# Another order of the calls on four engines in a pipelined four-layer block

## The diff under test

Every piece of a step now has a name and can be called alone. The loop over the steps is gone on TensorE, ScalarE, VectorE, GpSimd and the DMA-issuing engine, and each engine has a list of calls by step and name. On TensorE projections, own scores, values and the layers behind the attention stand between single score pairs, and some pieces of a step stand among those of the next. ScalarE, VectorE and GpSimd have new orders of their own. The pieces themselves, their waits and the sharing of the banks stay as they were, but for one product of GpSimd (`w1`, `w2` and their low parts are now four pieces), waits that moved with them, and the GpSimd wait for the adapter's rows, which now stands in `adapter_rows`. The order of the DMA issues of the SyncE queue is unchanged.

```diff
-        def steps(eng, step):
-            for t in range(-2, B - 1):
-                step(t, t % 2)
...
# TensorE, step -1 before
-                    own_keys()
-                    queries()
...
-                    keys_()
-                    own_scores()
...
-                    scores(0)
-                    scores(1)
...
-                    values("v", xs[odd], W["v"])
-                    scores(2)
-                    scores(3)
...
-                    values("vs", ss[odd], W["v"])
-                    scores(4)
-                    scores(5)
...
-                    keep_busy(5, M[2])
-                    scores(6)
-                    output_bias()
-                    scores(7)
-                    keep_busy(4, M[2])
# TensorE, the lists
-            step(B - 1, 1, without=("x2T", "x1T", "lin0", "lin1", "pT", "pool", "pool_rest",))
+            step(-2, 0)
+            step(-1, 1, "ks", "q", "scores0", "scores1")
+            step(-1, 1, "ss", "scores2")
+            step(-1, 1, "k", "scores3", "scores4")
+            step(-1, 1, "v", "scores5")
+            step(-1, 1, "vs", "bop")
+            step(-1, 1, "scores6")
+            step(-1, 1, "busy5", "busy4")
+            step(-1, 1, "scores7")
+            step(0, 0, "scores0", "scores1", "ks", "scores2", "scores3", "q", "k", "scores4")
+            step(0, 0, "fold_ad", "ss")
+            step(0, 0, "scores5", "fold_pT", "pv0", "scores6", "scores7", "v", "vs")
+            step(0, 0, "fold_pool")
+            step(1, 1, "scores0", "scores1", "pv1", "fold_h")
+            step(1, 1, "ks", "scores2", "scores3", "num0", "q")
+            step(1, 1, "num1", "k", "scores4", "scores5", "ss", "pv0", "scores6")
+            step(1, 1, "aT", "v")
+            step(1, 1, "scores7", "wo", "vs")
+            step(2, 0, "scores0")
+            step(1, 1, "x1T")
+            step(2, 0, "ks")
+            step(2, 0, "pv1")
+            step(2, 0, "scores1", "h", "scores2", "scores3", "num0", "num1", "ad", "scores4", "scores5", "pv0")
+            step(2, 0, "aT")
+            step(2, 0, "ss", "scores6", "scores7", "x2T")
+            step(2, 0, "wo", "v", "x1T")
+            step(B - 1, 1, "scores0")
+            step(2, 0, "lin0")
+            step(2, 0, "vs")
+            step(B - 1, 1, "scores1", "scores2")
+            step(2, 0, "lin1")
+            step(B - 1, 1, "pv1", "scores3")
+            step(B - 1, 1, "h", "num0", "num1", "scores4")
+            step(B - 1, 1, "ad", "scores5")
+            step(B - 1, 1, "srep", "scores6")
+            step(B - 1, 1, "aT", "pv0", "scores7", "wo", "x2T", "x1T")
             step(B, 0, "pv1")
-            step(B - 1, 1, "x2T")
-            step(B - 1, 1, "x1T")
             step(B - 1, 1, "lin0")
-            step(B, 0, "num")
+            step(B, 0, "num0", "num1")
             step(B, 0, "h")
+            step(B - 1, 1, "lin1")
             last("aT", 0, 2)
-            step(B - 1, 1, "lin1")
             last("aT", 1)
...
# ScalarE, its start
+            step(-1, 1, "w_v", "qf")
+            step(-1, 1, "w_o", "kf", "put")
+            step(-1, 1, "vself")
+            step(-1, 1, "v")
+            step(0, 0, "shi")
+            step(-1, 1, "raw")
...
# VectorE, step -1 before
-                    products()
-                    split("v")
-                    split("o")
-                    for c in range(NC2):
-                        nc.vector.tensor_copy(bvb[:, c, :], bcol[:, 8 + c:9 + c].to_broadcast([P, P])).then_inc(sem("bvb"), 1)
-                    unit(0)
-                    unit(1)
-                    own_negated()
-                    for u in range(2, 8):
-                        unit(u)
-                    maxima(0, t + 1, odd)
-                    maxima_turn(0, t + 1, odd)
...
# VectorE, its start and the last batch's start
+            step(-1, 1, "w_v")
+            step(-1, 1, "prod", "unit0", "unit1", "unit2", "unit3", "unit4", "unit5", "unit6", "unit7")
+            step(-1, 1, "nself", "maxima0", "turn0")
+            step(-1, 1, "bvb", "unit8", "unit9", "unit10", "unit11", "unit12", "unit13", "bop")
+            step(-1, 1, "unit14", "unit15", "maxima1")
+            step(-1, 1, "w_o")
...
-            step(B - 1, 1, "x1")
-            step(B - 1, 1, "x2f")
-            step(B - 1, 1, "x1Tlo")
-            step(B - 1, 1, "x2Tlo")
...
+            step(B - 1, 1, "masked", "x1")
+            step(B - 1, 1, "x2f", "x2Tlo", "x1Tlo")
             step(B - 1, 1, "x3a")
...
# GpSimd, step 2 and on
+            step(2, 0, "hlo", "lwlo")
+            step(2, 0, "att", "rstd", "w1", "w1lo")
+            step(2, 0, "w2")
+            step(2, 0, "xb", "x2Tlo", "w2lo", "x1b2")
+            step(2, 0, "tv", "linear_split1")
+            step(B - 1, 1, "xb")
+            step(2, 0, "linear_split2")
+            step(2, 0, "adapter2", "adapter3")
+            step(B - 1, 1, "rstd", "tv", "x1b2")
+            step(B - 1, 1, "w1", "w2", "w2lo")
+            step(B - 1, 1, "w1lo")
```

More of the change, by code:

```diff
@@ L310, in block4, with at_work, chosen @@
         block = ctx.enter_context(nc.Block())
[L313 to L318, removed]
+        def at_work(t):
+            return {n: 0 <= t + o < B for n, o in zip("ABCEFG", (2, 1, 0, -1, -2, -3))}
+        def chosen(on, only):
+            return (lambda stage, name: on[stage] and (not only or name in only)), (
+                lambda name: not only or name in only)
         def half(i):
@@ new lines, in step @@
+                    if want("q"):
+                        queries()
+                    if want("k"):
+                        pe.wait_ge(sem("kf"), 1)
+                        keys_()
+                    if want("ss"):
+                        own_scores()
+                    if want("scores0"):
+                        pe.wait_ge(sem("ones0"), 32)
+                        scores(0)
+                    if want("scores1"):
+                        scores(1)
+                    if want("v"):
+                        free("v")
+                        pe.wait_ge(sem("w_v"), 2)
+                        values("v", xs[odd], W["v"])
@@ new lines, in step @@
+                    if want("scores2"):
+                        scores(2)
+                    if want("scores3"):
+                        scores(3)
+                    if want("vs"):
+                        free("vs")
+                        values("vs", ss[odd], W["v"])
+                    if want("scores4"):
+                        scores(4)
+                    if want("scores5"):
+                        scores(5)
+                    if want("busy5"):
+                        pe.wait_ge(sem("vself"), 1)
+                        keep_busy(5, M[2])
@@ L762, in step @@
+                    if want("scores6"):
+                        scores(6)
+                    if want("bop"):
+                        output_bias()
+                    if want("scores7"):
+                        scores(7)
+                    if want("busy4"):
+                        keep_busy(4, M[2])
                     return
                 if t == 0:
-                    pe.wait_ge(sem("ones1"), 32)
+                    if want("scores0"):
+                        pe.wait_ge(sem("ones1"), 32)
@@ L1250, in step, with late_masks @@
                 if t == 1:
-                    identity_and_gate(3)
+                    if want("eye3"):
+                        identity_and_gate(3)
                 if t == 2:
-                    linear_split(1)
-                    linear_split(2)
-            steps(pool, step)
-            step(B - 1, 1)
+                    if want("linear_split1"):
+                        linear_split(1)
+                    if want("linear_split2"):
+                        linear_split(2)
+            def late_masks():
+                pool.wait_ge(sem("pv_done"), done(B - 1, 2))
+                for b in range(1, B):
+                    mask_rows(b)
@@ L1277, in last @@
                                             ALU.pow).then_inc(sem("rstd"), 1)
+            step(-2, 0)
+            step(-1, 1, "ssplit", "xsplit", "q_low", "khi", "ones1")
+            step(-1, 1, "stack_k", "linear0")
+            step(-1, 1, "natural0")
+            step(0, 0, "ssplit")
+            step(-1, 1, "natural1")
+            step(0, 0, "xsplit", "tv")
+            step(0, 0, "q_low")
+            step(0, 0, "natural2", "khi")
+            step(0, 0, "natural3")
+            step(1, 1, "ssplit")
+            step(0, 0, "linear1")
+            step(1, 1, "xsplit", "xb")
+            step(0, 0, "adapter0")
+            step(1, 1, "q_low", "khi")
+            step(1, 1, "att", "eye0")
+            step(0, 0, "mask0")
+            step(0, 0, "adapter1")
+            step(1, 1, "w1")
+            step(1, 1, "linear2", "w1lo")
+            step(1, 1, "w2", "w2lo", "linear3", "x1b2")
+            step(1, 1, "tv", "eye1", "eye2", "eye3")
+            step(2, 0, "hlo", "lwlo")
[9 more added lines that the diff above has]
```

(104 more changed lines are left out.)

660 lines of the change are left out of this document (403 added, 257 removed).

## What the kernel has to compute

```python
x = x + _L0_cond_ref(x, side, lens, Wq, bq, Wk, bk, Wv, bv, Wo, bo, b_prev, b_self)
x = x + _L1_cond_ref(x, lang, W1, b1, W2, b2, gamma, beta)
x = x + _L2_cond_ref(x, subject, weight, bias)
x = x + _L3_cond_ref(x, W1, b1, v, kind)
# L0: attention, 16 heads of 16; queries from side + b_self, keys from x + b_prev,
#     one more key and value of the token's own; weights = softmax(score / 4)
# L1: relu(h @ w1 + b1) @ w2 + b2, residual, layer norm with gamma and beta of the language
# L2: x @ W.T + b with the weight of the subject
# L3: scores = tanh(x @ W1 + b1) @ v; softmax over a mask of the kind; weighted sum / count
```

## Where the time went without the edit

| what | before |
|---|---|
| time, median of 3 runs (lowest to highest) | 157.79 us (156.89 to 158.57) |
| the profiled execution's own time | 156.82 us |
| its span on the slowest core (all cores) | 155.0 us (148.2 to 155.0) |
| TensorE busy | 136.5 us, 88% |
| VectorE busy | 108.1 us, 70% |
| GpSimd busy | 95.2 us, 61% |
| ScalarE busy | 84.6 us, 55% |
| mean granted TensorE clock, slowest core | 0.967 |

### Its profile

How to read it: one execution, slowest core, us unless ns; L and a number is a source line. 1 busy time by engine, 2 the same in 40 slices (tenths; PEclk the granted TensorE clock), 3 DMA queues, 4 the chain that set the end, 5 groups by cost and what they waited for, 6 DMA issues and landing times.

```text
span 155.0 us, 3518 instructions; the slowest of 8 cores (148.2 to 155.0 us)
## 1 busy us (share of the span) xinstructions
PE 136.5 (88%) x1177; PEld 113.6 (73%) x1177; DVE 108.1 (70%) x259; ACT 84.6 (55%) x185; POOL 95.2 (61%) x119
## 2 busy tenths in 40 slices
PE   6999799749998989999989999998982999879892
PEld 6999698538875768978967768966651988669671
DVE  5466989866588085697367987429617478698973
ACT  3437221027664296476756867597877066733650
POOL 8816099607695426499964549999699518361030
PEclk9999969986999999999999999999998699999999
DMA  4665536497632845332652000610020510002006
GB/s 140 162 244 174 183 130 212 70 362 247 198 137 56 313 189 171 133 126 84 143 196 64 6 1 1 192 53 2 4 68 0 153 51 6 0 0 68 0 6 203
DMA packets 12202, 17.63 MB, mean 114 GB/s; under 512 B 2272, under 2 KB 9384, under 8 KB 12184
## 3 DMA queue, kind: packets, MB, share of 16 engines
q1 hardware_dynamic: 10064, 11.15, 22.0%
q0 software_dynamic: 1616, 5.85, 12.7%
q10 hardware_dynamic: 504, 0.40, 0.9%
HBM read 9.91 MB, written 1.05 MB: 71 GB/s over the span
## 4 chain that ended last, share of the span: by engine, by line
PE 52%; DVE 16%; issue 10%; DMA 9%; ACT 8%; ACTq 1%; SPq 1%; DVEq 0%
PE M L481 9%; DMA xsin<-in_xsT 6%; PE ST L481 4%; PE PV L481 4%; PE ST L596 4%; PE PV L596 4%; DMA qst<-mT 3%; ACT pt L1324 3%; DVE mx L1718 3%; PE ST L615 3%; PE SN L596 2%; PE M L489 2%; PE SN L708 2%; PE SN L481 2%; PE M L646 1%
## 5 line engine op out<-in xcount | busy, mean ns | idle before, releaser
L1324 ACT ACTIVATE pt<-ST 128x512 f32<-128x512 f32 x26 | 14.6, 602 | 12.3 <-PE ST L615 12.2
L1718 DVE TENSOR_REDUCE mx<-SN 128x2 f32<-128x512 f32 x26 | 16.8, 680 | 3.3 <-PE SN L619 3.2
L1718 DVE TENSOR_REDUCE mx<-M 128x2 f32<-128x512 f32 x18 | 11.8, 684 | 2.1 <-PE M L619 2.1
L615 PE MATMUL ST<-qst,kst 64*128 64x256 f32 x52 | 9.4, 314 | 4.2 <-DMA qst<-mT 3.0
L1051 POOL TENSOR_TENSOR ss<-xsin,ss 128x512 fp32r<-128x512 f32 x3 | 3.8, 1282 | 14.0 <-ACT ss L1297 14.0
L1324 ACT ACTIVATE pt<-M 128x512 f32<-128x512 f32 x18 | 10.2, 600 | 2.8 <-PE M L615 2.1
L615 PEld LDWEIGHTS ST<-qst,kst 64*128 64x128 f32 x52 | 6.3, 185 | 7.0 <-issue 5.5
L1718 DVE TENSOR_REDUCE mx<-ST 128x2 f32<-128x512 f32 x14 | 9.3, 681 | 0.7 <-remote 0.7
L619 PE MATMUL SN<-kst,qst 63*128 63x256 f32 x52 | 9.5, 319 | 0.0
L481 PE MATMUL M<-kst,x2T 128*128 128x320 f32 x20 | 5.1, 371 | 3.4 <-issue 3.1
L1324 ACT ACTIVATE pt<-SN 128x512 f32<-128x512 f32 x14 | 8.0, 607 | 0.1
(11 more groups left out here) (305 smaller groups left out, 449.8 us busy)
## 6 DMA issues: line engine op xcount, KB each, us to landing
qst<-qp SPq DMA_DIRECT2D x18, 128.0 KB
kst<-kp SPq DMA_DIRECT2D x15, 128.0 KB
xsin<-in_xsT SPq DMA_DIRECT2D x3, 512.0 KB, 5.9
xr<-in_x SPq DMA_DIRECT2D x4, 256.0 KB
qst<-aT SPq DMA_DIRECT2D x6, 128.0 KB
kst<-x1T SPq DMA_DIRECT2D x6, 128.0 KB
out<-ob SPq DMA_DIRECT2D x3, 256.0 KB, 2.3
qst<-mT SPq DMA_DIRECT2D x28, 2.0 KB
```

The source lines that it names most:

```text
L615: keys = nc.tensor.matmul(keys_bank(t, 2 * pair + e)[:, half * S:half * S + S], kst[par][lo_:lo_ + MROW + 1, pair, half * P:half * P + P], ...
L1324: nc.scalar.activation(pt[:, g, :, j, :], keys_bank(t, s)[:].rearrange("p (h q) -> p h q", h=2), ACT.Exp, scale=SCALE).then_inc(sem("exp_d ...
L1718: nc.vector.tensor_reduce(out=mx[odd][:, :, 8 * (s // 8) + PH * (1 - s % 2) + s // 2 % PH], in_=rows_bank(t, s)[:].rearrange("p (h k) -> p ...
```

## A guess before measuring

TensorE was taken to set the pace where most of the change acts, with gains only at the two ends: 157.8 - 2.0 (start) - 2.5 (drain) + 1.5 (new waits) = 154.8 us, range 151.0 to 158.2 us.

## On the chip

Change in run time: +3.8%.

The changed kernel takes 163.6 us (median of 4 runs, 161.56 to 164.73), the kernel before in the same comparison 157.45 us. The ratio is 1.038, with an interval of 1.019 to 1.056: slower, by 6.1 us, against a forecast of 154.8 us.

What follows compares the result with a forecast made beforehand.

Steps and rivals of the forecast that it cites:

- TensorE sets the pace in the middle: Between the batches, 90 to 105 us: TensorE is busy 14.73 of 15 us, so a new order can gain little.
- the put of the row maxima comes about 1.8 us earlier: At the start, before the next batch's first score pair: earlier put, shorter gap, 2.0 us won with the clock's part.
- The two transposes ahead of the last weighted sum fill TensorE's wait of 3.06 us: At the drain: transposes of x2 and x1 go first, the weighted sum fills the wait; 2.5 us won.
- New waits in the full middle cost 1.5 us: In the full middle between the batches: 1.5 us set against the gains for new waits.

## Looking back

### Why the prediction was wrong

The change made the kernel slower by 6.1 us (157.45 to 163.6 us, ratio 1.038, interval 1.019 to 1.056), against a forecast of 154.8 us and a range that ended at 158.2 us. The main cause is the new order of the first step: it moves the key projection of batch 1 behind three score pairs, so these keys are issued into the key tile at 27.0 us instead of 22.8 us, and the first score pair of step 0, which the whole pipeline stands behind, starts at 34.2 us instead of 30.7 us (medians of eight cores). In two kernels that differ only in the order of the first step, the new one costs 3.2 us on the median core (156.2 against 153.0 us; in each run the median of the eight cores' spans, and of these the median). That it is the keys within this step is read from the trace, where the pair's wait ends with their DMA; no kernel moved the key projection alone. Three further costs come on top. Along one path of kernels from the changed one (158.5 us on the median core), the first step put back gives 2.2 us, the order of the tail after it 2.1 us, one call of VectorE 1.2 us, and GpSimd's order from step 2 on 1.9 us. So the first step and the tail's order weigh about the same on this path, and the tail, with GpSimd's part, comes to more. The path ends at 151.1 us, where the kernel before has 152.8 us in the same comparison; its time is 156.9 us against 157.9 us, ratio 0.995 (0.989 to 1.001). So the four account for the whole loss. What is left of the change is worth 1.7 us on the median core, and in the time it is not clear of noise.

Point by point:

- *TensorE sets the pace in the middle, and a new order can win little there.* Right in the main. From the first pair of step 0 to the last attention output the median of the cores is 89.0 us instead of 90.6 us, and 87.3 us with both ends in the old order and one VectorE call moved back.
- *At the start the put of the row maxima comes about 1.8 us earlier, for 2.0 us.* This is the step that failed. It took the wait of 2.96 us for the put as the only one, and asked what would make the put earlier. The put was issued no earlier: at 26.33 us instead of 26.35 us on the slowest core, and at 26.2 us instead of 25.0 us on the median of the eight. VectorE, whose splits and copies had moved away, stood 1.37 us for the pair behind the key product, and its small instruction that joins the maxima and the own scores took 0.91 us instead of 0.17 us (0.91 to 1.22 us on all eight cores). And the same score pair writes the rows of batch 1, so it needs that batch's keys too. They had been there in time only because their product stood ahead of the pairs. The wait on the slowest core became 4.14 us, for the keys. In place of the 2.0 us to be won, the first pair starts 3.5 us later, and 3.2 us of that reach the end of the median core.
- *The two transposes ahead of the last weighted sum fill TensorE's wait of 3.06 us, for 2.5 us.* The mechanism is right: the wait is gone, and the six products behind it take 1.12 us instead of 1.94 us. But the stretch up to the last attention output is 1.3 us shorter only (33.3 instead of 34.6 us from the first weighted sum of batch 2 on): the last weighted sum itself now comes 27.6 us instead of 24.3 us after that first one. The term of 2.5 us was about twice too large.
- *New waits in the full middle cost 1.5 us.* About the size, though the forecast did not say where: before step 2 TensorE waits 0.9 to 1.7 us on every core of the changed kernel, where it waited on none. The puts of batch 2 are issued 3.27 us instead of 1.26 us after the weighted sum of step 1, because VectorE turns the maxima behind one more unit, whose score pair comes late. With this one call moved (and both ends in the old order) six cores of eight no longer waited, the stretch to the next weighted sum fell from 14.1 to 11.4 us, and the median core from 154.2 to 153.0 us. Where the wait was longer, it cost twice: with both ends in the old order, on a core that waited 2.15 us, the twelve products of the next projection and the weighted sum behind them ran at a clock of 0.70 and 0.73 of full speed on average, 2.48 us instead of 1.7 us and 2.25 us for 24 products of the sum, of which all 32 take 1.93 us otherwise.
- *Nothing was counted for the tail.* This is the other step that is missing. From the first transpose of the last attention output to the end the kernel takes 32.9 us instead of 28.9 us. The forecast read only the start of the drain, though the diff reorders the tail on four engines. With the tail alone in the old order it takes 30.1 to 30.3 us on seven cores of eight. In the changed kernel ScalarE's scaling of a finished output stands ahead of the last exponentials (it stood behind them before), so that TensorE waited 2.00 us and the first of the last products took 2.05 us. The rest is GpSimd's order: with its calls from step 2 on in the old order too, the tail is 28.3 to 28.9 us on all cores.

The price of a part depended on the others. With the tail alone put back the time did not move (163.5 us), with the first step alone by 1.2 us, with both by 3.3 us, and only with the fourth part was the loss gone. Two things make this so. The time is that of the slowest core, and in the kernels with the old tail one or two cores of eight had one VectorE instruction stretched to 3 us beside GpSimd's splits; with the tail alone and with both ends put back, the slowest core of the profiled execution was such a core. And the lists of the engines fit each other: with both ends and all of GpSimd's calls in the old order, and the three other engines new in between, ScalarE stood 7.10 us in step 1 for weights that GpSimd had not yet made, and the kernel took 164.5 us instead of 160.3 us; with only the mask gathers and ScalarE's scaling moved back in the changed kernel it took 166.2 us.

Left open is the split of the tail's 2.8 us among its calls: the one kernel that moved two of them alone was slower. Open too is how GpSimd's order makes the other 1.7 us of the tail.

### What to carry to other kernels

When a pipelined kernel is given a new order, list all that its first full step needs, not only the wait that ended last before: what came just in time behind that wait is the next one, here the keys, for which TensorE waited 4.14 us once their product stood behind three score pairs. Move a producer and its reader on another engine together, and take the turn, copy or put that a transfer hangs on ahead of work that can itself wait. Read a reordering at both ends of each engine's list, and judge its parts on the median core beside the slowest, or a rare stall on one core hides what a part is worth.

### What was not expected of the hardware

- A short VectorE instruction can last as long as a whole run of GpSimd instructions beside it. `tvv`, a product of two tiles of 128x128, took 0.56 us on one core and 3.05 us on another of the same kernel, where six GpSimd instructions stood back to back; it ended 0.16 us after the last of them. In all, it took 2.99 to 3.09 us on seven cores of four kernels with the old tail, each time ended 0.14 to 0.16 us after such a run, and these are the seven cores whose tail was 2 to 3 us too long. Where it began 0.28 us ahead of the run it took 0.56 us. Nor is it always held to the end of a run: in the changed kernel, some 20 us earlier, it took 1.30 us and ended at 107.42 us, 0.14 us after one GpSimd instruction (106.00 to 107.28 us), while the next already ran (107.24 to 108.01 us). The small `mneg` of 128x16 took 0.17 us free and 0.91 us while GpSimd subtracted `kp` (24.74 to 26.03 us; the VectorE instruction ended at 26.06 us). The Trainium skill, page "SBUF — State Buffer", section "SBUF: two separate sides", says that a VectorE operation with two SBUF inputs and a GpSimd operation that reads SBUF share one port pair under a lock: whichever starts first holds it for its whole instruction, and the other is blocked. The 0.56, 1.30 and 0.91 us here agree with it; the 3.05 us are longer than a block by one GpSimd instruction, of which the longest in that run took 0.73 us.
- The eight cores reach step 0 at different times though they run the same program: from 28.6 to 33.2 us in the kernel before, from 32.0 to 35.1 us in the changed one. The four stretches from the second weighted sum of batch 0 to the last weighted sum agree between the cores to 0.05 us in the kernel before.
